# Scatters of the second layer one per pair of iterations, gate sums of the first layer one batch ahead, and fewer spacers between gathers

### What is the reference?

```python
xn = _layernorm(x, axis=-1)
s = _L0_attn_ref(xn, W, b)                 # one head, causal mask
# _L0_ffn_ref: y = layernorm(xn)
#   abel    = gelu(y @ aw1 + ab1) @ aw2 + ab2
#   nonabel = rotate(moe(y))               # 6 experts, the best 2 of each token
#   gate    = sigmoid([abel, nonabel] @ gc_w + gc_b)
#   ffn     = xn + abel * (1 - gate) + nonabel * gate
x = x + s * _silu(ffn)
xn = _layernorm(x, axis=-1)
s = _L1_attn_ref(xn, Mq, Mk, Mv)           # 8 heads, 512 x 512 scores each
g = _silu(_L1_ffn_ref(xn, Wg, bg, W1, b1, W2, b2))   # 8 experts, the best 1
x = x + s * g
```

### Which lines change?

The scatters go one in two iterations, so that they end at iteration 105 instead of 127. In the first layer `gate_sums(bt)` moves ahead of the mixing of batch bt - 1; ScalarE does the gate's tanh and scaling before the silu's tanh; TensorE turns rows and computes scores for the second layer one to two chunks later; `space()` is left out after the second gather of a tile where a power or an addition follows; and the last gathers are spread over six iterations instead of seven.

```diff
-            def gather(g):
+            def gather(g, alone=False):
...
-                    space()
+                    if not (alone and w):
+                        space()
...
-                first = 4 + (0, 2, 4, 6, 8, 9, 11)[bt - 1] if bt < B else NTH
+                first = 4 + (0, 2, 4, 6, 8, 10)[bt - 1] if bt < B - 1 else NTH
                 if bt <= B:
                     residual(bt - 1)
                 if first < NTH:
-                    gather(NTH + first)
+                    gather(NTH + first, 2 <= bt)
                 if 2 <= bt:
                     power(bt - 2)
-                if first + 1 < NTH and bt != 5:
-                    gather(NTH + first + 1)
+                if first + 1 < NTH:
+                    gather(NTH + first + 1, True)
... (TensorE)
-                if n == 2 and bt > 2:
+                if n == 3 and bt > 2:
                     next_T(bt - 3)
                 down(c)
-                if n == 3 and bt > 2:
-                    next_scores(bt - 3)
+                if n == 0 and bt > 3:
+                    next_scores(bt - 4)
+            next_scores(B - 4)
... (ScalarE)
                 gelu(bt * AC + 1)
+                if bt:
+                    gate_tanh(bt - 1)
+                    first_part(bt - 1)
+                gelu(bt * AC + 2)
                 if bt > 1:
                     silu_tanh(bt - 2)
-                if bt:
-                    gate_tanh(bt - 1)
-                if bt:
-                    first_part(bt - 1)
                 if bt > 2:
                     norm_rows(act, bt - 3)
-                gelu(bt * AC + 2)
                 gelu(bt * AC + 3)
+                if bt + 1 < B:
+                    gelu(bt * AC + 4)
                 if bt > 2:
                     next_store(bt - 3)
-                if bt + 1 < B:
-                    gelu(bt * AC + 4)
-            silu_tanh(B - 2)
             gate_tanh(B - 1)
             first_part(B - 1)
+            silu_tanh(B - 2)
... (VectorE)
+            gate_sums(0)
             for bt in range(1, B + 2):
-                if bt <= B:
-                    gate_sums(bt - 1)
                 if 2 <= bt:
                     finish(bt - 2)
                 if bt <= B:
                     gate_scales(bt - 1)
+                if bt < B:
+                    gate_sums(bt)
                 if 2 <= bt:
                     next_stats(bt - 2)
... (GpSimd, second layer)
                         if now == 0:
                             pool.wait_ge(t_slot, 1)
-                        for g in range(max(min(now * 3 // 8, NT), 0), max(min((now + 1) * 3 // 8, NT), 0)):
+                            pool.wait_ge(t_zf[2], 16)
+                        for g in range(max(min(now // 2, NT), 0), max(min((now + 1) // 2, NT), 0)):
```

### Where does the old version spend its time?

One profiled execution on the slowest core, in us unless ns is written; L12 is line 12 of the kernel. 1 busy time (PEld: TensorE's weight loads), 2 busy tenths in 40 slices (PEclk: granted clock), 3 DMA queues, 4 the chain that ended last, 5 costly groups with the idle time before them and its releaser, 6 DMA issues.

```text
span 716.9 us, 19568 instructions
## 1 busy us (share of the span) xinstructions
PE 626.8 (87%) x6221; PEld 443.8 (62%) x6222; DVE 496.5 (69%) x1302; ACT 415.2 (58%) x1144; POOL 447.6 (62%) x663
## 2 busy tenths in 40 slices
PE   4799889786876997896799999995999999999994
PEld 3667767686875865675354555554999845555442
DVE  5678776667665716998488888883444477887884
ACT  2575334443443454776666787773444367878793
POOL 7775888887068869974122476764333258878782
PEclk9999999999999999998999999998999999999997
DMA  8995111144566621110010000001222101111110
GB/s 230 289 301 149 42 45 56 56 113 87 104 114 127 128 56 33 31 24 13 1 32 2 8 32 24 24 28 35 69 70 70 56 21 42 32 32 31 32 46 16
DMA packets 69466, 48.34 MB, mean 67 GB/s; under 512 B 8011, under 2 KB 63750, under 8 KB 69382
## 3 DMA queue, kind: packets, MB, share of 16 engines
q1 hardware_dynamic: 62332, 34.09, 18.4%
q0 software_dynamic: 6144, 12.63, 7.3%
q10 hardware_dynamic: 906, 0.55, 0.3%
HBM read 24.00 MB, written 23.24 MB: 66 GB/s over the span
## 4 chain that ended last, share of the span: by engine, by line
PE 41%; POOL 23%; issue 17%; DVE 8%; DMA 5%; ACT 3%; SPq 1%; DVEq 0%; ACTq 0%; POOLq 0%
PE bank L1746 6%; PE bank L1817 5%; PE bank L1826 5%; POOL vs L1658 5%; POOL pool_xy L1056 5%; PE bank L1012 4%; DMA xg<-x_half 4%; PE bank L1726 3%; POOL xn_all L1634 3%; PE bank L1115 2%; POOL spacer L1051 2%; PE bank L1125 2%; DVE nmx L2058 2%; PE bank L579 2%; PE bank L1105 1%
## 5 line engine op out<-in xcount | busy, mean ns | idle before, releaser
L1891 ACT ACTIVATE pb<-bank,nmx 128x512 f32<-128x512 f32 x256 | 173.5, 691 | 65.5 <-DVE nmx L2058 62.6
L2058 DVE TENSOR_REDUCE nmx<-bank 128x2 f32<-128x1024 f32 x128 | 155.1, 1215 | 13.3 <-PE bank L1746 11.8
L1227 ACT ACTIVATE turns<-bank,cols 128x128 f32<-128x128 f32 x148 | 46.4, 364 | 65.5 <-PE bank L1115 41.4
L1658 POOL TENSOR_TENSOR vs<-vt_first,rz 128x256 f32<-128x256 f32 x64 | 39.4, 615 | 70.9 <-DVE rz L2034 69.9
L1726 PEld LDWEIGHTS bank<-pb,vs 128*32 128x32 f32 x2048 | 54.5, 110 | 37.6 <-issue 19.4
L1726 PE MATMUL bank<-pb,vs 128*32 128x128 f32 x2048 | 69.6, 275 | 2.0 <-POOL vs L1658 2.0
L382 POOL DMA_INDIRECT x_half<-pool_xy,slot x64 | 62.3, 973 | 10.6 <-issue 10.6
L1746 PE MATMUL bank<-qk 64*128 64x512 f32 x256 | 65.6, 622 | 1.6 <-ACT pb L1891 1.1
L1746 PE MATMUL bank<-qk_first 64*128 64x512 f32 x256 | 64.6, 619 | 2.2 <-ACT pb L1891 1.0
L1658 POOL TENSOR_TENSOR vs<-vt,rz 128x256 f32<-128x256 f32 x64 | 39.2, 615 | 36.5 <-DVE rz L2034 32.1
L1691 POOL COPY xn_all<-w 128x512 f32 x39 | 23.9, 615 | 51.3 <-PE bank L1817 49.2
(11 more groups left out here) (275 smaller groups left out, 1450.6 us busy)
## 6 DMA issues: line engine op xcount, KB each, us to landing
y_half<-ys SPq DMA_DIRECT2D x74, 64.5 KB
x_half<-zero SPq DMA_DIRECT2D x2, 2368.0 KB, 17.6
xg<-x_half SPq DMA_DIRECT2D x74, 64.0 KB
x_sorted<-zero SPq DMA_DIRECT2D x1, 2496.0 KB, 18.5
xn_all<-x_sorted SPq DMA_DIRECT2D x39, 64.0 KB, 1.8
y_sorted<-xn_all SPq DMA_DIRECT2D x39, 64.0 KB, 1.6
x_all<-in_L_attn_x_dram SPq DMA_DIRECT2D x8, 256.0 KB, 6.8
w<-in_L_ffn_W_dram SPq DMA_DIRECT2D x1, 2048.0 KB, 11.9
```

Source lines behind the costliest of these rows:

```text
L1658: pool.tensor_tensor(vs[s][:, :, :], vt[bt % 2][:, n // 2 % TT, :, :].rearrange("p j d -> p (j d)") .unsqueeze(1).broadcast_to([P, 2, D]), ...
L1891: act.activation(pb[s + ab][:, :], psum[score_banks(k) + ab], ACT.Exp, bias=nmx[:, s + ab:s + ab + 1], scale=1.0, accum_out=zz[:, s + ab:s ...
L2058: dve.tensor_reduce(nmx[:, s:s + 2], banks[:, score_banks(k):score_banks(k) + 2, :], AX.X, ALU.max, negate=True).then_inc(n_mx, 1)
```

### What were the times without the change?

| | before |
|---|---|
| median of the runs | 713.91 us |
| the profiled execution's own time | 718.61 us |
| its span in the profile | 716.9 us |
| mean granted TensorE clock | 0.976 |
| busy PE, DVE, ACT, POOL | 626.8, 496.5, 415.2, 447.6 us |
| chain that ended last, by engine | PE 41%, POOL 23%, issue 17%, DVE 8% |
| of it the gathers (L1056) and the spacers (L1051) | 5% and 2% |
| gathers into `yg_first` (L1056) | 32, median 962 ns |
| scatters into `x_sorted` (L1645) | 32, median 1007 ns, starts 403.7 to 489.8 us |
| wait of PE L1810 (the first turning of an expert block) for the load of `x_sorted`, 455 to 496 us | 7.2 us |

### What was expected?

It took the wait for the last scatters before the second layer's experts, and GpSimd then TensorE in the first layer's mixing, as limits. Minus 5, minus 1.5, plus 0.5, minus 2.5 and minus 0.5 gave minus 9: 705 us, between 699 and 712.

### What happened to the run time?

The edit saved 1.3% of the run time.

| | before | after |
|---|---|---|
| median of 9 runs each | 715.83 us | 705.97 us |
| range of the runs | 711.11 to 719.82 us | 702.10 to 709.75 us |
| ratio to before, 95% interval | | 0.9865 (0.9831 to 0.9900) |
| the profiled execution's own time | 718.61 us | 703.88 us |
| its span | 716.9 us | 702.2 us |

The change makes the kernel 1.35% faster, about 9.7 us of 715.8. The two profiled executions differ by 14.7 us, more than the medians, so the traces have to be read stage by stage.

What follows compares the result with a forecast made beforehand.

Steps and rivals of the forecast that it cites:

- The hole, minus 5: Fourth attention body to second layer's experts: earlier scatters close the 6.07 us hole, apart from about 1 us of refilling.
- The slow clock behind the hole, minus 1.5: Experts' start: without idleness the slow start of eight matmuls (1.83 us, later 0.89) and the next eight goes, minus 1.5.
- A denser GpSimd in attention, plus 0.5: Attention: one scatter in each pair brings GpSimd near its limit for 32 pairs; six value buffers absorb most, plus 0.5.
- Fewer spacers, minus 2.5 with TensorE as the next limit at about 8.5 us a batch: First layer's mixing: two spacers fewer relieve GpSimd until TensorE limits; 0.4 us for each of six batches, minus 2.5.
- The gate sums a batch ahead, a gain of 0.5: First layer's mixing: ScalarE round trip leaves VectorE's way, but mixing waits for TensorE's batch; together a gain of 0.5.
- strongest case for the other side: VectorE's wait delays turned rows 2 us in seven batches, dense scatters stall attention 4: 725 us; slower by over 1%: 0.06.

### Why was the prediction right?

The forecast of 705 us came out: 705.97, ratio 0.9865. The main cause is the hand-off from the second layer's attention to its experts. TensorE stood 7.2 us at its first turning of an expert block, waiting for rows whose last scatter had started 4.3 us before; one scatter in two iterations instead of three in eight starts the last one 20.6 us ahead, and the stretch in which the chain of waits shows no work there, the hole, falls from 6.07 to 0.60 us. With this alone the kernel ran at 0.9913 of before, 6.2 us less. With the whole change but its scatters begun 22 iterations later, at the same rate, it ran at 1.0003: the end of the scatters counts, not their rate.

The terms of the sum, point by point:

- **The hole, minus 5.** Right: the wait for the last scatters closes. It lost 5.47 us, and the stage from first score to first turning went from 146.2 to 140.9 us.
- **The slow clock behind the hole, minus 1.5.** Wrong, though hidden in the sum. The step was that without the idle time the slow matmuls behind it go too. The first two groups of eight took 1.50 and 1.71 us after the change (1.83 and 1.32 before), against 0.89 at full clock. From the first turning to the third such group the traces show 6.2 to 6.3 us without the hole and 5.8 to 7.0 with it. With a hole of 0.60 us TensorE still pauses from 480.3 us to the first turning at 482.2, and the granted clock is 0.83 from 480 to 490 us, a mean of its two levels.
- **A denser GpSimd in attention, plus 0.5.** No cost can be seen: from the first score to the end of the last exponentials it is 140.6 us in after and 140.7 in before. From 455 to 480 us the chain of after is TensorE without a gap, where before it ran through scatters and value scaling. A cost shows only when the dense scatters run into the end of the body: with their start moved 22 iterations later the hole is 7.24 us instead of 6.07.
- **Fewer spacers, minus 2.5 with TensorE as the next limit at about 8.5 us a batch.** Right in size and mechanism. With fewer spacers and the new spread of the gathers alone, the first layer's mixing (first residual addition to first score) took 74.2 us instead of 77.1, and a batch 8.42 us instead of 8.96 with nothing but TensorE in the chain. The kernel's time fell by more, 5.6 us (3.3 to 7.9); what lies above the stage's 2.9 has no cause shown.
- **The gate sums a batch ahead, a gain of 0.5.** This is the step that failed. Alone this order made the kernel 0.56% slower, about 4 us. Beside the other parts, leaving it out gave 0.9891 (0.9826 to 0.9956) against 0.9865 with it, no difference that can be told, and a batch is 0.16 us longer with it (8.58 against 8.42). The prediction named the risk, VectorE held by the wait for TensorE's newer batch, as its strongest case for the other side, at 2 us in each of seven batches. With this order alone that wait is there, 4.7 us in two batches, and the last tile's rows are gathered too late for it, 2.58 us of the chain. In the whole change neither is left in the steady batches from 284 to 312 us, but the order doesn't pay. With the old order and fewer spacers TensorE sets the batch, 8.42 us, and VectorE waits up to 0.50 us in it for TensorE, so there is nothing for a shorter VectorE round to gain. And the new order makes that round longer. It takes the gate sums, some 0.6 us of work, out of the place between mixing and the final multiplication, where they had hidden ScalarE's tanh: VectorE now idles 0.52 us there. It also moves VectorE's addition to `x_all` onto GpSimd's residual addition, where it takes 1.96 us instead of 0.69; but the old order had its own collision, a tiny multiplication of 1.23 us instead of 0.15, so this adds only about 0.2 us. These parts are read from the traces; no run separates them.

So the total was right by the two large terms; two small gains, 1.5 for the clock and 0.5 for the gate order, did not come, nor did the cost of 0.5. With these three at nothing the forecast's sum is 7.5 us. The two large terms measured 8.4 in the traces (5.47 and 2.9), and the medians 9.9, with an interval of 7.2 to 12.1. That the median lies within 1 us of the forecast is in part luck.

### What carries over to other kernels?

When a later stage waits for the last of many small jobs of a slow engine, look at when the last job ends, and spread the jobs so that they end early, as long as the engine still keeps its own pace: here a rate from three to four in eight iterations was worth 6.2 us, and the same rate begun late nothing. When an engine is full to 8.3 of 9 us and another to 8.8 of 9, work taken from the first gives only the distance to the second: 0.87 us of spacers out of each batch gave 0.54 us. Reordering for overlap has to be tried apart from what comes with it: here the order alone cost 4 us; beside the fewer spacers and the new spread of the gathers it was harmless, and it had no share of the gain that can be seen.

### What did the runs show of the hardware?

**VectorE's elementwise operations on two tensors wait out GpSimd's addition.** VectorE's 128x512 addition took 1.96 us beside it and 0.69 us without it. Before the change the operation that fell on GpSimd's addition was a tiny one. The timeline of before, 279 to 298 us:

```profile
286.12 1.17 POOL L1056 DMA_INDIRECT pool_xy<-y_half,slot  x1 [0.17 <-issue]
...
286.49 0.69 DVE L1402 TENSOR_TENSOR x_all<-x_all,turns 128x512 f32<-128x512 f32 x1
...
287.10 1.87 DVE L1379 TENSOR_TENSOR gw<-gg,w1t 128x4 f32<-128x4 f32 x1
...
287.67 1.27 POOL L1074 TENSOR_TENSOR turns<-turns,xn_all 128x512 f32<-128x512 f32 x1
```

Four elements a row take 1.87 us beside the addition, and about 0.15 us elsewhere. The gather beside the 128x512 addition left it at 0.69 us. The Trainium skill states this in "SBUF — State Buffer", section "Who interferes with whom": a VectorE instruction with two inputs in SBUF contends with a GpSimd instruction that reads SBUF. The trace agrees (1.96 us against 0.69). The same section says "Issue order, not op shape, decides who blocks." Here VectorE's record starts 0.11 us before GpSimd's (290.99 and 291.10 us), in the rows above even 0.57 us before (287.10 and 287.67), and it was VectorE that waited; the records don't show when either took the ports. The price per batch was 1.7 us before, 1.3 in the whole change and 1.1 with fewer spacers and the old order. By the chains it can lengthen the batch only where VectorE's round sets it: so in the whole change, at 8.58 us, and not with fewer spacers and the old order, where TensorE sets 8.42.

**The same code varies by several us.** In untouched stages the traces differ by up to 4.8 us ahead of the mixing (266.0 to 270.8) and 3.2 us behind the hand-off (219.6 to 222.8), and the runs of one kernel spread over 9 us. A gain of 3 us had to be read from stage lengths, and was only borne out by the ratios.
